# Five weight loads of a fused two-layer kernel move from SyncE's queue to ScalarE's

## The edit

The loads of tiles 11 to 15 are taken out of SyncE's program and put into ScalarE's, each behind a tanh of its own: the load of tile j stands behind the tanh of tile j-2. The loads of tiles 3 to 10 and from 16 on stay with SyncE. A load waits for the same semaphore count as before.

```diff
                 up_load(sp, FRONT_TILES[0] + 2)
                 write_images(sp, 1, (0, 1))
-                up_load(sp, FRONT_TILES[1] + 2)
                 ring_load(sp, UNITS[0])
-                write_images(sp, 1, (2,))
-                up_load(sp, FRONT_TILES[2] + 2)
-                write_images(sp, 1, (3,))
+                write_images(sp, 1, (2, 3))
                 ring_load(sp, UNITS[0] + 1)
-                up_load(sp, FRONT_TILES[3] + 2)
                 max_row(sp, UNITS[0])
-                for j in FRONT_TILES[4:]:
-                    up_load(sp, j + 2)
...
                 act_tanh(act, FRONT_TILES[1])
+                up_load(act, FRONT_TILES[1] + 2)
                 act_project(act, 1, 3)
                 act_tanh(act, FRONT_TILES[2])
+                up_load(act, FRONT_TILES[2] + 2)
                 act.wait_ge(s_rT, so_far(s_rT, 1))
                 nc.scalar.copy(gT[:], MISC[0:NE, :]).then_inc(s_rTc, 1)
                 act_tanh(act, FRONT_TILES[3])
+                up_load(act, FRONT_TILES[3] + 2)
                 act_max_copy(act, UNITS[0])
                 for j in FRONT_TILES[4:]:
                     act_tanh(act, j)
+                    up_load(act, j + 2)
```

## What the kernel has to compute

```python
for attn, ffn in ((_L0_attn_ref, _L0_ffn_ref), (_L1_attn_ref, _L1_ffn_ref)):
    xn = _layernorm(x, axis=-1)
    s = attn(xn, ...)          # softmax(q k^T * scale + mask or bias) v, then Wo
    g = _silu(ffn(xn, ...))    # (silu(x W_gate) * (x W_up)) W_down, over shared part and experts
    x = x + s * g
```

## The kernel as it stood

| What | Value |
|---|---|
| time, median of 3 runs | 2339.62 us (2337.78 to 2343.34) |
| profiled execution, its own time / span | 2333.17 us / 2331.4 us |
| PE (TensorE matmul) busy | 2123.6 us, 91% |
| DVE / ACT / POOL busy | 59% / 38% / 29% |
| PE idle before L393 for an up load (`upring<-up_img`) | 23.8 us in 8 waits, the longest 4.2 us |
| an up load, 512 KB, median from issue to landing | 4.4 us over all 176 |
| front of layer 1, second batch: SyncE issues loads 11, 12, 13 | 497.45, 505.66, 513.16 us |
| same front, 505 to 515 us: mean busy share of the DMA engines | 0.94 |

### Profiler output for the unedited kernel

How to read it: one execution, slowest core, us unless ns; L and a number is a source line. 1 busy time by engine, 2 the same in 40 slices (tenths; PEclk the granted TensorE clock), 3 DMA queues, 4 the chain that set the end, 5 groups by cost and what they waited for, 6 DMA issues and landing times.

```text
span 2331.4 us, 33812 instructions
## 1 busy us (share of the span) xinstructions
PE 2123.6 (91%) x12386; PEld 1435.3 (62%) x12386; DVE 1381.2 (59%) x2705; ACT 893.0 (38%) x1749; POOL 665.6 (29%) x831
## 2 busy tenths in 40 slices
PE   2389999989999999998999999999999999999998
PEld 1247557575666656675575755657556665666656
DVE  3565565656656666655657566565665666665664
ACT  2142452515524353333524245251452425433352
POOL 2332331313313232223313233141331323222331
PEclk7599999999999999999999999999999999999999
DMA  6813423243131532216231352324313253231530
GB/s 204 294 48 99 156 67 105 73 140 104 52 107 62 177 93 78 81 46 181 92 94 52 95 161 68 105 64 141 106 55 102 71 158 101 63 88 55 179 95 14
DMA packets 105604, 240.51 MB, mean 103 GB/s; under 512 B 17048, under 2 KB 27288, under 8 KB 105184
## 3 DMA queue, kind: packets, MB, share of 16 engines
q1 hardware_dynamic: 91184, 194.41, 27.6%
q0 software_dynamic: 14256, 43.94, 6.2%
HBM read 179.67 MB, written 57.82 MB: 102 GB/s over the span
## 4 chain that ended last, share of the span: by engine, by line
PE 69%; DMA 7%; DVE 7%; SPq 4%; ACT 3%; issue 3%; POOL 1%; DVEq 0%; ACTq 0%; POOLq 0%
PE bank L393 19%; PE bank L552 12%; PE bank L473 11%; PE bank L442 9%; PE bank L489 9%; PE bank L446 3%; DMA qring<-mneg 3%; DMA upring<-up_img 3%; PE bank L571 2%; SPq L351 2%; DVE nmax L724 2%; PE bank L499 1%; DMA k_img<-probs 1%; DVE probs L740 1%; ACT probs L630 1%
## 5 line engine op out<-in xcount | busy, mean ns | idle before, releaser
L724 DVE TENSOR_REDUCE nmax<-bank 128x1 f32<-128x512 f32 (+3 forms) x1056 | 651.7, 640 | 328.1 <-PE bank L446 315.2
L393 PE MATMUL bank<-xnT,upring 128*128 128x512 f32 (+1 forms) x2208 | 632.1, 409 | 24.5 <-DMA upring<-up_img 23.8
L630 ACT ACTIVATE probs<-bank 128x512 f32<-128x512 f32 (+1 forms) x864 | 469.0, 559 | 348.7 <-PE bank L473 335.1
L473 PE MATMUL bank<-qring,kring 128*128 128x512 f32 (+1 forms) x1056 | 476.9, 455 | 55.4 <-ACT probs L630 24.5
L442 PE MATMUL bank<-kring,qring 127*128 127x512 f32 (+3 forms) x1536 | 459.7, 352 | 32.9 <-DMA kring<-k_img 25.9
L393 PEld LDWEIGHTS bank<-xnT,upring 128*128 128x128 f32 x2208 | 402.2, 195 | 106.4 <-issue 32.0
L442 PEld LDWEIGHTS bank<-kring,qring 127*128 127x128 f32 x1536 | 271.3, 194 | 111.3 <-DVE nmax L724 52.6
L552 PE MATMUL bank<-wdown,hbuf 128*128 128x256 f32 x1408 | 327.5, 382 | 0.0
L473 PEld LDWEIGHTS bank<-qring,kring 128*128 128x128 f32 x1056 | 206.6, 197 | 190.3 <-ACT probs L630 100.3
L1505 POOL TENSOR_SCALAR_AFFINE_SELECT probs<-probs 128x512 f32<-128x512 f32 x256 | 162.5, 635 | 517.4 <-ACT probs L630 514.9
L552 PEld LDWEIGHTS bank<-wdown,hbuf 128*128 128x128 f32 x1408 | 260.2, 191 | 32.7 <-issue 1.7
(11 more groups left out here) (119 smaller groups left out, 1525.7 us busy)
## 6 DMA issues: line engine op xcount, KB each, us to landing
upring<-up_img SPq DMA_DIRECT2D x176, 512.0 KB, 4.4
q_img<-probs SPq DMA_DIRECT2D x96, 256.0 KB, 3.1
qring<-q_img SPq DMA_DIRECT2D x256, 64.0 KB, 1.9
kring<-k_img SPq DMA_DIRECT2D x64, 256.0 KB, 3.1
qring<-q_img SPq DMA_DIRECT2D x32, 384.0 KB, 4.6
k_img<-probs SPq DMA_DIRECT2D x48, 256.0 KB, 4.6
up_img<-hbuf POOLq DMA_DIRECT2D x22, 512.0 KB, 5.1
gring<-gate_img POOLq DMA_DIRECT2D x32, 256.0 KB, 3.7
```

Source lines behind the costliest of these rows:

```text
L393: last = nc.tensor.matmul(out_ap, part_a(a, pa, k), part_b(b, pb, k), start=(n == 0), stop=(n == len(steps) - 1))
L473: nc.tensor.matmul(SC[n % 2][:, 0:heads * w].rearrange("p (g n) -> p g n", g=heads), kring[l][:, ks, kt * P:(kt + 1) * P], qring[l][:, s, ...
L630: nc.scalar.activation(pr, pr if biased else scores, ACT.Exp, scale=scale).then_inc(s_exp, 1)
L724: nc.vector.tensor_reduce(nmax[:, u % 2, g0:g0 + heads, qt], MX[n % 2][:, 0:heads * w].rearrange("p (g n) -> p g n", g=heads), AX.X, ALU.m ...
```

## A guess before measuring

TensorE was taken to bound the kernel; 23.8 us of waits plus 14 us of slower clock made about 38 us, less 8 x 1.5 us gave 26 us gained: 2314 us, range 2302 to 2331 us.

## Measured

The edit saved 1.6% of the run time.

Timed beside each other, the kernel before took 2341.46 us (2337.78 to 2343.34) and the changed one 2303.33 us (2298.78 to 2304.94), a ratio of 0.9836 with a 95% interval of 0.9816 to 0.9856.

What follows compares the result with a forecast made beforehand.

Steps and rivals of the forecast that it cites:

- The bound: Front of the second layer: TensorE bounds the kernel and waits once per batch for the load of tile 13, 23.8 us.
- The head start: Second batch: the load of 13 can start 2.9 us earlier, at 510.31, covering most of the 3.64 us wait.
- The clock: Tile 13's matmuls behind the wait: slower clock adds 0 to 2.46 us, say 1.8 on average, 14 us more.
- the load of tile 11: Issued later, behind a tanh, it arrives between 505 and 508 but is wanted at 506.53: about 0.5 us a batch lost.
- the rest of the wait for tile 13: With the DMA engines 0.94 busy there, the load of 13 may leave 0.5 us of wait.
- the row of maxima comes last: Unit 4 needs the row issued at 515.97, taking 3 to 5 us; it would come last by some 0.5 us.
- 12 us of give-back: The three things that take some back, 8 x 1.5 us over the eight batches, subtracted from 38 us.

## Review

### Why the prediction was right, and where its sum was off

**The bound was read rightly.** The main cause of the 38 us is that the 512 KB load of up tile 13 stood behind the last images and a ring in SyncE's queue and landed too late, so that TensorE waited for it in every batch and in seven of eight then ran the tile's matmuls at the lower clock, in part or all of them. Sent from ScalarE, the load leaves 5.7 us ahead of the transpose of unit 4's maxima instead of 2.2 to 3.6 us. The wait of TensorE for up loads fell from 23.8 to 0.7 us in the trace. With that load alone moved to ScalarE the kernel took 2302.2 us; with it alone moved forward inside SyncE's queue, and nothing on ScalarE, 2301.8 us; with the four others moved and this one left, 2324.9 us; with it on ScalarE but behind the copy of the maxima, 2331.4 us. Before it was 2338.9 us beside these runs.

**The head start was a little larger than forecast in the batch that was read.** The forecast had the load of 13 start 2.9 us earlier in the second batch, at the end of a tanh; it went out with the start of that tanh, and against the transpose of the maxima 3.5 us earlier. In the eight batches it is 2.1 to 3.5 us.

**The clock was counted rightly.** The forecast put 14 us on matmuls that ran slower behind a long wait. The matmuls of the up tiles, 2208 before and after, took 13.8 us less. In the seven traces, the 12 matmuls behind a wait of 0.16 to 1.77 us took 2.96 to 3.06 us, and behind waits of 2.04 to 4.18 us they took 4.28 to 5.46 us. The granted clock was 0.50 between 521 and 525.5 us of the trace before and 1.00 in the windows of the same stretch after. The Trainium skill, TensorE: Matmul & The Clock Gate, "What's actually happening", has the two levels 1.2 and 2.4 GHz and nothing between; the rows agree, with 0.50 and 1.00 of full speed in the windows that lie within one level.

**Wrong: the load of tile 11 was to take back 0.5 us a batch.** The forecast set 4.4 to 7.4 us for it to land, counted from the end of the tanh ahead of it. In the second batch it went out at 493.90, with the start of that tanh (494.01) and not at its end, and landed in 4.1 us, at about 498.0, some 3.4 us ahead of its first use at 501.38. No wait for it is in the trace; this term of 4 us was nothing.

**Too large: the rest of the wait for tile 13.** 4 us were forecast; 0.7 us of wait for the load and 1.2 us for VectorE, which had to read the accumulator first (about 0.17 us in each of seven batches), were measured.

**Near in size, wrong in its reason: the row of maxima comes last.** 4 us were forecast, on the ground that the row, sent when it was before, would be the last thing missing once the load of 13 is early. TensorE now waits for it at the start of unit 4 in six of eight batches, by 0.25 to 1.75 us, 5.6 us together. But with the load of 13 alone moved, to ScalarE or forward in SyncE's queue, the row was waited for there in one batch of eight only, by 0.72 and by 0.27 us. What differs is the load of tile 14. In those two kernels SyncE sends it 0.6 us behind the row; in the changed kernel ScalarE sends it 0.2 us ahead of the row. The 8 KB row then landed in 3.7 to 5.9 us, within about 0.3 us of the 512 KB load in every batch, against 2.7 to 4.9 and 2.5 to 4.4 us. The third batch of the changed kernel, its timeline and the times to landing of the two issues (KB, us):

```profile
783.55 0.33 ACTq L378 DMA_DIRECT2D upring<-up_img  x1
783.74 0.55 SPq L370 DMA_DIRECT2D qring<-mneg  x1
...
789.74 0.47 PE L473 MATMUL bank<-qring,kring 128*128 128x512 f32 x1 [1.75 <-DMA qring<-mneg]
```

```profile
upring<-up_img ACTq DMA_DIRECT2D x1, 512.0 KB, 5.8
qring<-mneg SPq DMA_DIRECT2D x1, 8.0 KB, 5.9
```

No run moves the load of 14 alone, so that its place is the cause is argued from these traces and not shown.

So the forecast's 12 us of give-back measured 0.7 + 1.2 + 5.6 = 7.5 us, and 23.8 + 13.8 - 7.5 = 30.1 us. From the transpose of unit 4's maxima to that of unit 5's, where all this happens, the eight batches lost 28.5 us; the 1.6 us between the two are not accounted for. 26 us were forecast.

**Not foreseen: the timed gain is larger than the traced one.** 38.1 us were timed, and 2303.3 us lies close to the lower end of the forecast range, 2302 us. The profiled execution of the kernel before took 2333.17 us, at the low end of its other runs beside the experiments (2332.7 to 2349.5 us), while the changed kernel's took 2302.82 us, close to its median. So the sum started from a trace with 6 to 8 us less to lose than the median run. The granted clock on record says where at least a part of them lies: its mean was 0.965 in the traced execution, 0.962 in the median of the 26 other runs beside the experiments, and 0.959 to 0.961 in the four slowest of them (2347.3 to 2349.5 us). By estimate from these figures, 0.003 of 2340 us is 7 us of TensorE's work. The longer runs thus spent more time at the lower clock. The wait for tile 13 differed from batch to batch in that one trace, 1.47 to 4.18 us, and the kernel with the four other loads moved, which keeps part of the wait, spread over 15 us (2312.5 to 2327.7) where the kernels rid of it spread over 6 to 8. Longer waits for tile 13 in the untraced runs would fit all of this; no trace shows them, so that stays open.

**Not needed: ScalarE.** Nothing in the gain hangs on the second queue. Moving the loads of 11, 12, 14 and 15 as well changed the time by 1 us, within the scatter (2303.3 against 2302.2 us), although in the traces the stretch behind the transpose of unit 4's maxima is longer with it: 120.8 us in the eight batches, against 115.2 us with the load of 13 alone on ScalarE and 113.3 us with it forward in SyncE's queue.

### What to carry to other kernels

Where one load is waited for in a loop, find what stands ahead of it in its queue and whether it needs to: here one line moved within one queue was worth as much as five loads moved to another engine. Count the clock with the wait, since a wait of 2 to 4 us on TensorE cost another 1.3 to 2.5 us behind it. Look at what a moved load is sent ahead of: here an 8 KB row sent 0.2 us behind a 512 KB load landed together with it. Take the size of a gain from the spread of the timed runs as well as from one trace, above all where the wait that is removed varies from batch to batch.

### What the runs showed of the hardware

A later issue can land hardly later: the same 512 KB took 6.4 to 8.9 us when sent behind images and ring with the DMA engines full, and 3.5 to 4.1 us when SyncE was made to hold it back 2.8 to 4.2 us, or 3.6 to 4.0 us from ScalarE at that moment; the kernel with the held load was at 2333.0 us no slower than before (2338.8 us beside it).

The queue did not decide it: from ScalarE's queue, with SyncE's images and ring in flight, the same load took 5.5 to 9.0 us.

The issue of a DMA that stands behind a tanh in ScalarE's program is recorded with the start of the tanh, 504.47 us for both in one place and 493.90 against 494.01 us in another, so the 0.60 us of the tanh did not delay it.
